# Graph network on one core: one-hot rows three groups ahead, fewer TensorE steps in the tail, and two steps by one-row transfers in odd chunks

### What does this kernel compute?

```python
# layer 0
phi_all = h @ phi_w.T + phi_b
e = (h[dst] - h[src]) @ theta_w.T + theta_b + phi_all[src]
out = segment_max(e, dst)                # 0 for a node without edges
x = layernorm(x + out)
# layer 1
m = relu(x[src] + edge_attr)
neigh = segment_sum(m, dst)
x = layernorm(x + (1.0 + eps) * x + neigh)
```

### What was edited?

One-hot rows are made three groups ahead instead of two. In odd chunks of the loops step 1 also comes by one-row transfers: SyncE issues 64 rows in even chunks and 192 in odd ones (before 96 in each), ScalarE 64 in each (before 32), 16 after each of four widenings (before 8), and GpSimd starts at step 2 of the odd chunks. TensorE picks 8 steps of the first tail chunk in layer 0 (before 14) and 10 in layer 1; GpSimd gathers the others. The histogram's batches are spread anew over the groups.

```diff
@@ -34,11 +34,11 @@
     B = 8
     BATCHES = T // B
 
-    BATCHES_OF = [[(), (0,), (1, 2), (3, 4), (5,), (6, 7), ()], [(), (0, 1), (2, 3), (4, 5), (6, 7), (), ()]]
+    BATCHES_OF = [[(), (0,), (1, 2), (3, 4), (5,), (6, 7), ()], [(), (0,), (1, 2), (3, 4), (5, 6), (7,), ()]]
 
     FIRST_BATCHES_OF = [(2, 3, 4), (5, 6, 7), (8, 9, 10), (11, 12, 13), (14, 15), (), ()]
-    TAIL_BATCHES_OF = [[(), (0, 1), (2, 3), (4,), (5, 6), (7, 8), ()], [(), (9, 10), (11, 12), (13, 14)]]
-    LAST_BATCHES = (15,)
+    TAIL_BATCHES_OF = [[(), (0, 1), (2, 3), (4, 5, 6, 7)], [(), (8, 9), (10, 11), (12, 13)]]
+    LAST_BATCHES = (14, 15)
     TAIL_STEPS = sum(TAIL)
     TAIL_BATCHES = [B] * (TAIL_STEPS // B) + ([TAIL_STEPS % B] if TAIL_STEPS % B else [])
     HUGE = 3.4028234e38
@@ -66,9 +66,11 @@
     GROUP = 2
     PICKED = 14
     GROUPS = PICKED // GROUP
+
+    HOT_AHEAD = 3
     POOLED = T - PICKED
     PICKED_OF = [[PICKED, PICKED - 1], [PICKED, PICKED]]
-    TAIL_PICKED = [[PICKED, 8], [PICKED, 8]]
+    TAIL_PICKED = [[8, 8], [10, 8]]
     TAIL_GROUPS = [[-(-n // GROUP) for n in of] for of in TAIL_PICKED]
     assert all(-(-n // GROUP) == GROUPS for of in PICKED_OF for n in of)
     KEY_ROWS = MAIN + 2
@@ -78,10 +80,12 @@
     LAYER_PICKED = MAIN + 1
     ROUND = 12582912.0
 
-    SP_ROWS = 96
-    SP_AT_ONCE, ACT_AT_ONCE = 32, 8
+    SP_ROWS = [[64, 192], [64, 192]]
+    ACT_ROWS = [[64, 64], [64, 64]]
+    SP_AT_ONCE = 32
+    BROUGHT = [[(a + b) // P for a, b in zip(*of)] for of in zip(SP_ROWS, ACT_ROWS)]
+    BROUGHT_MOST = max(map(max, BROUGHT))
     ROW_BYTES = 4 * D
-    assert (GROUPS - 3) * ACT_AT_ONCE == P - SP_ROWS
     Q_STEPS = 10
     X_PARTS = [0, 32, 64, K]
     TABLE_PARTS = [[(j, j + 1) for j in range(J)],
@@ -107,7 +111,7 @@
     edge_full = edge_attr[0:(P - 1) * STEPS, :].rearrange("(p t) d -> p (t d)", t=STEPS)
     edge_last = edge_attr[(P - 1) * STEPS:E, :].rearrange("(p t) d -> p (t d)", p=1)
 
-    at_dram = nc.dram_tensor("row_starts", [MAIN, P], i32).ap()
+    at_dram = nc.dram_tensor("row_starts", [MAIN, BROUGHT_MOST * P], i32).ap()
     row_bytes = [rows.bitcast(u8).rearrange("n b -> (n b)").unsqueeze(0) for rows in (c_dram, x1_dram)]
     key_all = bass.AP(tensor=key_dram.tensor, offset=0, ap=[[0, P], [1, KEY_ROWS * PICKED * P]])
     edge_all = bass.AP(tensor=edge_attr.tensor, offset=0, ap=[[STEPS * D, P], [1, LAST * D]])
@@ -199,10 +203,10 @@
         count, has_h = (diag[0:HI, h, 0:LOW] for h in range(2))
         total, end_f = (hot_both[0:HI, h * P:h * P + LOW] for h in range(2))
         end_i = lane_i[0:HI, 0:LOW]
-        row_at = sb("row_at", [1, SP_ROWS], i32)
-        act_row_at = sb("act_row_at", [1, P - SP_ROWS], i32)
-        at_src = hot_both[0:MAIN, 0:P].bitcast(i32)
-        at_made = hot_both[0:MAIN, P:2 * P].bitcast(i32)
+        row_at = sb("row_at", [1, max(map(max, SP_ROWS))], i32)
+        act_row_at = sb("act_row_at", [1, max(map(max, ACT_ROWS))], i32)
+        at_src = hot_both[0:MAIN, 0:BROUGHT_MOST * P].bitcast(i32)
+        at_made = hot_both[0:MAIN, BROUGHT_MOST * P:2 * BROUGHT_MOST * P].bitcast(i32)
 
 
 
@@ -328,14 +332,14 @@
             all_tail = sum(rows_of[0][slot::2])
             pooled = [T - PICKED_OF[of][slot] for of in range(2)]
             first = [T if (of, slot) == (0, 0) else pooled[of] for of in range(2)]
-            main = [(PAIRS - 1) * (pooled[of] - 1) for of in range(2)]
+            main = [(PAIRS - 1) * (pooled[of] - BROUGHT[of][slot]) for of in range(2)]
             start = layer * (first[0] + main[0] + all_tail) + first[layer] - (0 if slot else FROM_X)
             j = tail_number(pair, slot)
             if j is not None:
                 return 16 * (start + main[layer] + sum(rows_of[layer][slot:j + 1:2]))
             if not isinstance(pair, int):
-                return pair * (16 * (pooled[layer] - 1)) + 16 * start
-            return 16 * (start + pair * (pooled[layer] - 1))
+                return pair * (16 * (pooled[layer] - BROUGHT[layer][slot])) + 16 * start
+            return 16 * (start + pair * (pooled[layer] - BROUGHT[layer][slot]))
 
         def picked_steps(layer, pair, slot):
 
@@ -429,7 +433,7 @@
                 sp.dma_start(key_src[rows + MAIN + 1:rows + KEY_ROWS, :].bitcast(i32),
                              bass.AP(tensor=src_t.tensor, offset=KEY_AT[1] * P + h * KEY_HALF,
                                      ap=[[KEY_HALF, 1], [1, KEY_HALF]])).then_inc(key_loaded, 16)
-            sp.dma_start(at_src, bass.AP(tensor=src_t.tensor, offset=0, ap=[[T * P, MAIN], [1, P]]))\
+            sp.dma_start(at_src, bass.AP(tensor=src_t.tensor, offset=0, ap=[[T * P, MAIN], [1, BROUGHT_MOST * P]]))\
               .then_inc(at_src_loaded, 16)
             sp.dma_start(eps1[:, :], eps.partition_broadcast(P)).then_inc(small_loaded, 16)
             sp.dma_start(src_nat, src).then_inc(src_loaded, 16)
@@ -459,18 +463,20 @@
                 start = (pair * 2 + slot + 1) * (PICKED * P) - n
                 sp.dma_start(srcs[:, slot, 0:n], key_all[:, bass.ds(start, n)]).then_inc(srcs_loaded[slot], 16)
 
-            def load_row_at(pair, slot):
-                sp.dma_start(row_at[:, :], at_dram[bass.ds(pair * 2 + slot, 1), 0:SP_ROWS]).then_inc(row_at_loaded, 16)
+            def load_row_at(layer, pair, slot):
+                n = SP_ROWS[layer][slot]
+                sp.dma_start(row_at[:, 0:n], at_dram[bass.ds(pair * 2 + slot, 1), 0:n]).then_inc(row_at_loaded, 16)
 
             def bring_rows(layer, slot):
 
-                for i in range(0, SP_ROWS, SP_AT_ONCE):
+                for i in range(0, SP_ROWS[layer][slot], SP_AT_ONCE):
                     _, starts = nc.values_load_multi_w_load_instructions(
                         row_at[0:1, i:i + SP_AT_ONCE], engines=[mybir.EngineType.SP], min_val=0,
                         max_val=(N - 1) * ROW_BYTES,
                         skip_runtime_bounds_check_because="src is below the number of nodes")
                     for k, start in enumerate(starts):
-                        sp.dma_start(gath[i + k:i + k + 1, slot, 0:D].bitcast(u8),
+                        t, p = divmod(i + k, P)
+                        sp.dma_start(gath[p:p + 1, slot, t * D:(t + 1) * D].bitcast(u8),
                                      row_bytes[layer][:, bass.ds(start, ROW_BYTES)]).then_inc(rows_gathered[layer][slot], 16)
 
             def load_edges(slot, t0):
@@ -499,7 +505,7 @@
                 for slot in range(2):
                     sp.wait_ge(scanned, at(0, pair, slot) - 1)
                     load_idx(0, pair, slot, pair * (2 * T) + slot * T, T)
-                    load_row_at(pair, slot)
+                    load_row_at(0, pair, slot)
                     load_srcs(0, pair, slot)
                     sp.wait_ge(row_at_loaded, pair * 32 + (32 * 0 * (PAIRS - 1) - 16 * (1 - slot)))
                     store(slot, pair * (2 * T) + (slot - 2) * T, T)
@@ -539,7 +545,7 @@
                 for slot in range(2):
                     sp.wait_ge(scanned, at(1, pair, slot) - 1)
                     load_idx(1, pair, slot, pair * (2 * T) + slot * T, T)
-                    load_row_at(pair, slot)
+                    load_row_at(1, pair, slot)
                     load_srcs(1, pair, slot)
                     sp.wait_ge(row_at_loaded, pair * 32 + (32 * 1 * (PAIRS - 1) - 16 * (1 - slot)))
                     store(slot, pair * (2 * T) + (slot - 2) * T, T)
@@ -630,18 +636,19 @@
                    .then_inc(widened, 1)
 
             def load_row_at(layer, pair, slot):
-                act.dma_start(act_row_at[:, :], at_dram[bass.ds(pair * 2 + slot, 1), SP_ROWS:P])\
+                a, n = SP_ROWS[layer][slot], ACT_ROWS[layer][slot]
+                act.dma_start(act_row_at[:, 0:n], at_dram[bass.ds(pair * 2 + slot, 1), a:a + n])\
                    .then_inc(act_row_at_loaded, 16)
 
             def bring_rows(layer, pair, slot, i):
 
                 _, starts = nc.values_load_multi_w_load_instructions(
-                    act_row_at[0:1, i:i + ACT_AT_ONCE], engines=[mybir.EngineType.Activation], min_val=0,
+                    act_row_at[0:1, i:i + ACT_ROWS[layer][slot] // (GROUPS - 3)], engines=[mybir.EngineType.Activation], min_val=0,
                     max_val=(N - 1) * ROW_BYTES,
                     skip_runtime_bounds_check_because="src is below the number of nodes")
                 for k, start in enumerate(starts):
-                    row = SP_ROWS + i + k
-                    act.dma_start(gath[row:row + 1, slot, 0:D].bitcast(u8),
+                    t, p = divmod(SP_ROWS[layer][slot] + i + k, P)
+                    act.dma_start(gath[p:p + 1, slot, t * D:(t + 1) * D].bitcast(u8),
                                   row_bytes[layer][:, bass.ds(start, ROW_BYTES)])\
                        .then_inc(act_rows_gathered[layer][slot], 16)
 
@@ -657,7 +664,7 @@
                         if i == 2:
                             load_row_at(layer, pair, slot)
                         else:
```

(20 more changed lines are left out.)

### What does the profiler show before the change?

One profiled execution on the slowest core, in us unless ns is written; L12 is line 12 of the kernel. 1 busy time (PEld: TensorE's weight loads), 2 busy tenths in 40 slices (PEclk: granted clock), 3 DMA queues, 4 the chain that ended last, 5 costly groups with the idle time before them and its releaser, 6 DMA issues.

```text
span 3584.0 us, 56507 instructions
## 1 busy us (share of the span) xinstructions
PE 3100.0 (86%) x15667; PEld 2698.8 (75%) x15667; DVE 2686.9 (75%) x4925; ACT 1020.1 (28%) x608; POOL 2642.4 (74%) x2805
## 2 busy tenths in 40 slices
PE   5899999999999999994069999999999999999900
PEld 4788888888888888883058888888888888888700
DVE  6888988888898888886457677676767677676733
ACT  2122222222222222220123333333333333433310
POOL 7777777777777777774767777777777777777666
PEclk7999999999999999997589999999999999999955
DMA  3221211212122221212122323232232323232221
GB/s 100 44 67 43 66 44 44 66 43 66 43 66 44 44 66 43 66 41 59 36 63 61 103 61 101 61 91 72 66 96 61 102 61 102 61 101 44 67 61 39
DMA packets 133159, 230.02 MB, mean 64 GB/s; under 512 B 68279, under 2 KB 114008, under 8 KB 123401
## 3 DMA queue, kind: packets, MB, share of 16 engines
q0 software_dynamic: 89216, 68.70, 12.6%
q1 hardware_dynamic: 40690, 158.93, 12.5%
q10 hardware_dynamic: 3094, 0.88, 0.2%
HBM read 139.17 MB, written 89.11 MB: 64 GB/s over the span
## 4 chain that ended last, share of the span: by engine, by line
PE 52%; DVE 25%; issue 10%; POOL 5%; ACT 4%; DMA 1%; DVEq 0%; ACTq 0%; POOLq 0%
PE ps_c L906 50%; DVE scan L1157 11%; POOL rows_sb L827 5%; DVE rows_sb L1208 4%; DVE rows_sb L1188 4%; ACT node_wide L629 3%; PE ps_hist L893 2%; DVE ps_t L1183 1%; DVE hot_both L1110 1%; DVE hot_both L1113 1%; DVE gath L1256 1%; POOL gath L753 1%; ACT ps_t L687 0%; ACT ps_hist L687 0%; DVE mask L1197 0%
## 5 line engine op out<-in xcount | busy, mean ns | idle before, releaser
L906 PE MATMUL ps_c<-table,node_wide 128*128 128x480 f32 (+1 forms) x13800 | 2984.7, 376 | 221.9 <-issue 145.7
L906 PEld LDWEIGHTS ps_c<-table,node_wide 128*128 128x128 f32 x13800 | 2566.4, 188 | 598.1 <-issue 151.3
L753 POOL DMA_INDIRECT gath<-x_rows,idx x1281 | 1208.9, 944 | 423.0 <-issue 389.7
L753 POOL DMA_INDIRECT gath<-c_rows,idx x1275 | 1207.2, 947 | 407.4 <-issue 387.9
L629 ACT ACTIVATE node_wide<-rows_sb 128x2560 fp32r<-128x2560 bf16 (+1 forms) x351 | 810.4, 2309 | 2180.0 <-DVE rows_sb L1188 2162.9
L1208 DVE TENSOR_TENSOR rows_sb<-ps_c,mask 128x960 f32<-128x960 f32 (+1 forms) x351 | 398.3, 1135 | 609.4 <-PE ps_c L906 593.6
L1157 DVE TENSOR_TENSOR_SCAN scan<-ps_t,scan,gath 128x64 f32<-128x64 f32 (+1 forms) x2496 | 610.5, 328 | 3.1 <-ACT gath L693 1.7
L1188 DVE TENSOR_TENSOR rows_sb<-ps_t,threshold 128x2560 bf16<-128x2560 int16 (+1 forms) x351 | 515.3, 1468 | 12.2
L1214 DVE TENSOR_REDUCE gath<-rows_sb 128x96 f32<-128x960 f32 (+1 forms) x351 | 398.8, 1136 | 12.1
L827 POOL DMA_INDIRECT rows_sb<-scan_rows,end_sb x196 | 185.0, 944 | 62.1 <-issue 59.1
L1110 DVE TENSOR_TENSOR hot_both<-ps_t,dst_lo 128x896 bf16<-128x896 f32 x208 | 224.3, 1078 | 7.9 <-PE ps_hist L893 7.9
(11 more groups left out here) (125 smaller groups left out, 412.0 us busy)
## 6 DMA issues: line engine op xcount, KB each, us to landing
scan_rows<-scan SPq DMA_DIRECT2D x50, 1536.0 KB
spread<-edge_attr SPq DMA_DIRECT2D x24, 1536.0 KB
gath<-c_rows SPq DMA_DIRECT2D x2112, 0.2 KB
gath<-x_rows SPq DMA_DIRECT2D x2112, 0.2 KB
gath<-x_rows,idx POOLq DMA_INDIRECT x1281, 2.5
gath<-c_rows,idx POOLq DMA_INDIRECT x1275, 2.4
srcs<-src_key SPq DMA_DIRECT2D x37, 448.0 KB, 4.2
gath<-c_rows ACTq DMA_DIRECT2D x704, 0.2 KB
```

The lines of the kernel that those rows point to most:

```text
L753: pool.indirect_dma_start(gath[:, slot, t * D:(t + 1) * D], None, table, bass.IndirectOffsetOnAxis(ap=idx[:, slot, t:t + 1], axis=0),).the ...
L906: mm = pe.matmul(made if R_OF[j] < R else acc[ring][:, g, :], node_wide[:, ring, j, g, :], table[:, part, j * W_ROW:j * W_ROW + R_OF[j] * ...
```

### How long did it take before?

| what | value |
|---|---|
| time, median of 3 | 3588.38 us (3587.21 to 3588.91) |
| the profiled execution | 3585.78 us, span 3584.0 us |
| PE busy | 3100.0 us (86%) |
| DVE busy | 2686.9 us (75%) |
| POOL busy | 2642.4 us (74%) |
| ACT busy | 1020.1 us (28%) |
| PE busy in 1500:1600 (layer 0) | 96.55 of 100 us |
| PE busy in 2200:2300 (layer 1) | 96.29 of 100 us |
| POOL busy in the same stretches | 75.62 and 75.61 us, 81 gathers in each |
| first scans of three consecutive chunks of layer 1 | at 2207.70, 2269.44 and 2331.39 us |

### What happened to the run time?

About level: a run takes 0.38% less time than it did.

The changed kernel took 3574.21 us (3569.56 to 3576.24, 6 runs) beside 3587.28 us of the kernel before (6 runs): a ratio of 0.9962, 95% interval 0.9949 to 0.9975, so 13 us or 0.4% faster. That is outside the forecast range of 3510 to 3570 us.

What follows compares the result with a forecast made beforehand. The prediction took TensorE as the limit in the loops, GpSimd 1 or 2 us behind. Savings of 18 us (layer 0's loop), 30 us (layer 1's loop) and 3 us (both tails) led to 3537 us, range 3510 to 3570.

Steps and rivals of the forecast that it cites:

- TensorE sets the pace and GpSimd stands just behind it: In both loops: TensorE's work is 122 us per pair in layer 0, 120 in layer 1; GpSimd's gathers 124 and 122.
- the gather that odd chunks lose: In the loops: one GpSimd gather fewer, 1.25 us a pair, keeps GpSimd from becoming the new limit.
- Layer 0's loop gains 18 us: Layer 0's loop: one-hot rows a group earlier save 1.5 us a pair over some 12 pairs, 18 us.
- Layer 1's loop gains 30 us: Layer 1's loop: one-hot rows a group earlier save 2.5 us a pair over some 12 pairs, 30 us.
- hidden in the loops: Even chunks' indices and keys come some 18 us late, harmless because GpSimd ends a chunk some 30 us before its scan.
- The very stall: VectorE, a group earlier, stalls on even chunks' late keys: 4 us more in each of 24 pairs, 3684 us; slower 0.07.
- The tail brings 3 us, since late indices eat the rest: Both tails together: TensorE drops 26 and 17 us, GpSimd adds 7 and 5, late indices eat most; 3 us gained.

### Where the prediction failed, and where it held

**Main cause.** The change made a pair of chunks (an even one and an odd one) in layer 1 longer, 126.4 us instead of 123.7, where 121.2 us had been forecast. SyncE issues 192 one-row transfers for each odd chunk, which takes 73.7 us, more than a chunk lasts, and only then loads the next even chunk's keys. With one-hot rows three groups ahead VectorE wants them a group earlier, so it stood still for 15.3 us in each pair, and TensorE for 5.0 us. With rows two groups ahead again in layer 1, and nothing else changed, VectorE's wait was 1.9 us and the kernel took 3562.0 us. With nothing but that key load moved in among the transfers the kernel took 3527.9 us instead of 3574.2, and a pair 121.2 us. So this cost 46 us; without it the forecast of 3537 us would have been met or beaten.

**TensorE sets the pace and GpSimd stands just behind it: right.** With three groups ahead as the only edit the kernel took 3548.9 us, 38 us less, and in layer 1 a pair stopped at 122.4 us, which is 98 gathers of 1.249 us. With one gather less and the keys early it stopped at 121.2 us, 97 gathers. Each time VectorE then waited for gathers (81.3 and 53.7 us in 1000 us of layer 1), which the kernel before hardly did (5.9 us in all of layer 1). One detail missed: the prediction had the gather that odd chunks lose keep GpSimd from becoming the limit. It lowered that limit to 121.2 us, but with the keys early GpSimd was the limit in layer 1 all the same. The prediction took a pair of before as 123.8 us where the rows give 123.7, which changes nothing.

**Layer 0's loop gains 18 us: right.** It gained 19.1 us, 125.5 to 123.6 us a pair. Three groups ahead brought 1.5 us of the 1.9 (124.05 us a pair with that edit alone). The keys are nearly as late there, but by the median landing they come in time by less than a microsecond: their load was issued at 1260.60, the fastest took 3.6 us and the median 4.1, and VectorE asked at 1265.57, 27 us behind the end of the scan. In layer 1 one group more of the chunk is evacuated before the scan ends, and VectorE asks 17 us behind the scan's end.

**Layer 1's loop gains 30 us: wrong, it lost 24.9.** The prediction computed that keys and indices of even chunks come about 18 us late (24 us measured, 85.8 us of SyncE against the 61.9 of half a pair of before) and then said that this is hidden in the loops, because GpSimd is some 30 us ahead of the scans. That holds for the indices: with them as late and only the keys early, nothing was lost. It doesn't hold for the keys, which go to VectorE, and VectorE has no such reserve: it makes the rows, evacuates TensorE's groups and scans in one order of instructions. I used one engine's reserve for a delay that reaches two engines. The very stall stood in the prediction's sentence on how the kernel could become slower, priced at 4 us a pair in both layers, and slower had a chance of 0.07, which wasn't worked out from the time at which VectorE asks. In layer 1 it cost 5.2 us a pair (126.4 against 121.2), in the loop of layer 0 nothing.

**The stall feeds itself.** For the first odd chunk of layer 1's loop SyncE needed 85.7 us, while the next scan ended 59.3 us after SyncE's start. VectorE asked 16.5 us behind that scan, and the keys landed 5.4 us behind the index load, so VectorE waited 15.3 us already there (26.4 + 5.4 - 16.5). From then on the pair is as long as the loop through SyncE, 85.8 us of issuing and 40.6 us from there to the end of the scan that starts SyncE again. The second part holds the landing of the keys, 40 matmuls and two halves of a scan; as long as these take what they take here, room on GpSimd doesn't shorten a pair. The Trainium skill, Perfetto Trace Analysis, in "What 'DMA-bound' means", names an issuing engine's solid track of DMA slices as the sign of a limit by descriptor generation. This trace agrees in part: SyncE issued rows for 97 us of a pair's 126.4 (73.7 + 23.3) and still idled for 8 us of it, from 2317.4 to 2325.7, so the limit isn't its total load but the place of one transfer behind its longest burst.

**A second price: TensorE's clock.** Behind the stops of 5.0 us in three pairs of layer 1 (TensorE resumed at 2294.56, 2421.00 and 2547.38) the granted clock was 0.50 for 3 us, 0.58 to 0.72 for the next 3 us and then 1.00, and the 40 matmuls behind the first of them took 11.0 us instead of 8.6. This is 2.4 us of that pair, about as much as layer 1 lost against before. With the keys early the clock over layer 1's loop was 1.00 and its 5884 matmuls were busy for 1254.5 us; in the changed kernel it was 0.97 and they took 1273.5 us. The Trainium skill, TensorE: Matmul & The Clock Gate, Part 1, has two levels, 1.2 and 2.4 GHz; the 0.50 and 1.00 of the rows are these.

**The tail brings 3 us, since late indices eat the rest: about right in size, but partly by luck, since in layer 1 the reason was wrong.** Undoing the tail's part (fewer TensorE steps, more gathers) in the changed kernel gave 3576.2 us, 2 us more and within the noise. Alone on the kernel before the same part took 31 us off. But late indices aren't needed for that loss. With one-hot rows three groups ahead and SyncE on time, the stretch from layer 1's last odd chunk to the end took 370.1 us with the old tail and 375.0 with the new one, one trace each: the part cost 5 us there, the time of the 4 gathers that it adds in layer 1. GpSimd's gathers ran back to back in both of these traces, while in the kernel before it waited 21.3 us for indices there, and the added gathers fit into that wait. So in layer 1 it is enough that the faster loop has taken GpSimd's idle time; for layer 0 no run separates this from the late indices. In the changed kernel layer 0's end is 9.6 us shorter than before, 6.1 of them by the tail's part; layer 1's is 6.5 us shorter although the tail's part adds 2.2, so the rest came from the other parts of the change.

### What carries over to other kernels?

Gains that were measured apart don't add up when the parts share a limit: three groups ahead took 38 us off and the tail 31 us, and the whole change, both among it, 13 us, or 59 us with the keys early. Before a queue gets a long burst of small transfers, list what stands behind the burst in its order and who needs each of them when, engine by engine; a small load that another engine waits for belongs ahead of the burst or in the middle of it. And look for a loop: where the burst starts on a scan and the scan ends on what stands behind the burst, their sum is a floor for the period.

### What was not expected of the hardware?

- One-row transfers cost SyncE 0.38 us each (73.7 us for 192), for 0.2 KB each; of the 12.3 us for 32 of them about 2.1 us pass at the register loads ahead of them. ScalarE issued 16 in 5.3 us.
- A stop of 5.0 us was enough for TensorE's granted clock to fall to 0.50, and gaps of about 1 us, 33 of them in 1000 us of the kernel before, left it at 1.00 in that stretch.
- GpSimd's gathers, back to back, came every 1.249 us in the loops of every kernel here, so that a pair of layer 1 limited by them was their count times this number to a tenth of a microsecond (98: 122.4, 97: 121.2).
